# Cross-attention on eight cores: context loaded ahead of x, mask spread by a 128-row matmul into another bank, x in two halves, running maxima split in three steps

## Chip, cores and metric

The kernel runs on the 8 cores of one Trainium2 chip, one program on every core with no traffic between them. The metric is the device time in microseconds of the slowest core.

## What is computed

The reference is a cross-attention block with grouped keys, a residual and a layer norm, on x of 4 x 512 x 512, a context of 4 x 64 x 512 and a mask of 4 x 1 x 512 x 64 that is all zeros in the inputs (the kernel adds it all the same):

```python
q = hidden_state @ Wq + bq                      # 32 heads of 16
k = encoder_hidden_state @ Wk + bk              # 8 heads of 16
v = encoder_hidden_state @ Wv + bv
scores = jnp.einsum('bkgld,bksd->bkgls', q, k) * scale
scores = scores + encoder_attention_mask[:, :, None, :, :]
attn = jax.nn.softmax(scores, axis=-1)
out = jnp.einsum('bkgls,bksd->bkgld', attn, v)  # then back to (b, l, 512)
out = out @ Wo + bo
x = out + hidden_state
return (x - mu) * jax.lax.rsqrt(var + EPS) * gamma + beta
```

Everything is float32.

## The kernel before

Each core takes 256 tokens (half a batch) and all 32 heads. The 512 query columns are four chunks c = 0..3 of 128 (8 heads each), and the contraction over 512 is four slices k = 0..3 of 128. All float32 matmuls are issued as two instructions each in the trace (so one `queries(c)`, four slices, shows as x8). Every engine has its own program written out in the order in which it runs, and semaphores tie them together.

**SyncE** (L208 on) issues every load, in this order: mask_s (64 KB), x_top (384 KB, the slices 0 to 2 of x transposed), x_low_wq (384 KB, slice 3 of x beside the weights of query chunk 0), ctx_wk (392 KB, context beside Wk and small constants), wq chunk 1, wv, wq chunks 2 and 3 (256 KB each), then x for the residual, bo, Wo in two halves, gamma and beta. They all run in one queue, so the sum of the sizes ahead of a transfer says how much must move before it.

**TensorE** (L378 to L418) first opens six banks with matmuls of zeros (`zero_bank`, L370), spreads the mask over the four groups (`spread_mask`, L258: a matmul of 32 rows and 512 columns into bank ps_o), runs four more matmuls of zeros (`keep_busy(X_WAIT, ...)`), and then `queries(0)` (L292, into ps_w), `keys` (L243, into ps_o), `queries(1)` slices 0 and 1, `repeat_keys` (L252), `queries(1)` slices 2 and 3, `scores(0)` (L304), `values` (L267), `queries(2)` slices 0 and 1, `turn_values` (L275), `scores(1)`, `shift(0)` (L316: adds minus the maximum to the scores), the rest of the queries, and then chunk by chunk outputs (L339), turning (L348) and the projection (L361 to L367).

`queries(0)` waits for both parts of x. `keys` waits for ctx_wk and for `mask_kept`, since ScalarE must have copied the spread mask (L467) out of bank ps_o. `repeat_keys` waits for VectorE's kt (L572), `scores(c)` for VectorE's key blocks (L514), ScalarE's biased queries (L427) and the placed mask (L457).

**VectorE** takes, for each chunk, the block maxima of the scores (`peaks`, L523), forms the maximum over the two halves of the context and writes it as three bfloat16 parts whose sum is the float32 value (`max_parts`, L551 to L557, five instructions: the maximum is formed once in float32 and once rounded, and the rest after the first part also twice), and turns the rows (L559). `shift(c)` on TensorE waits for that. The block ends with the layer norm of two tiles of 128 tokens.

**ScalarE** runs the exponentials, copies the mask into the score banks and adds the biases. Its program begins with a small exponential (L465), for which its function table is loaded. **GpSimd** makes the picking matrices (L638 to L642), adds bo to x and makes the low parts of Wo.

Of the kernel before, what the change touches and what calls it, by code (L numbers as in the profile page):

```python
# [16 lines left out]
ALU = mybir.AluOpType  # L17
ACT = mybir.ActivationFunctionType
# [12 lines left out]
NK = D // P  # L31
# [8 lines left out]
SIDES = (slice(0, P // 2), slice(P // 2, P))  # L40
SCALE = 0.25
PARTS = 3
X_WAIT = 4

# [7 lines left out]
E_ALL = E_VHEAD + GRP  # L52


def cross_attention(nc, mask_s, x_top, x_low_wq, ctx_wk, wv, wq, wo, x_n, bo, gamma_beta, out):
    with ExitStack() as ctx:
        def sb(name, shape, dt=F32):
            return ctx.enter_context(nc.sbuf_tensor(name, shape, dt))
# [4 lines left out]
        def sem(name):  # L63
            return ctx.enter_context(nc.semaphore(name))

        mask_s_sb = sb("mask_s_sb", [HALF, 2 * T])
        mask_sb = sb("mask_sb", [P, 2 * T])
        x_top_sb = sb("x_top_sb", [P, NK - 1, T])
        x_low_wq_sb = sb("x_low_wq_sb", [P, T + NK * P])
        ctx_wk_raw = sb("ctx_wk_raw", [P, NK * (S + P) + E_ALL])  # L70
        ctx_wk_sb = ctx_wk_raw[:, 0:NK * (S + P)].rearrange("p (k n) -> p k n", k=NK)
        early_sb = ctx_wk_raw[:, NK * (S + P):NK * (S + P) + E_ALL]
        wv_sb = sb("wv_sb", [P, NK, P])
        wq_sb = sb("wq_sb", [P, NC - 1, NK, P])
        wq_first = x_low_wq_sb[:, T:T + NK * P].rearrange("p (k n) -> p k n", k=NK)
        ones = sb("ones", [P, D])
        mask_pick = sb("mask_pick", [HALF, P])
        ident = sb("ident", [P, P])
        wo_raw = sb("wo_raw", [P, NC, D])
        wo_hi = sb("wo_hi", [P, NC - 1, D], F32R)  # L80
# [10 lines left out]
        queries_t = sb("queries_t", [P, NC, T])  # L91

        half_max = sb("half_max", [P, QPC, 2, NB])
        tok_max = sb("tok_max", [P, QPC, NB])
        max_rest = sb("max_rest", [P, QPC, NB])
        max_cols = sb("max_cols", [P, NB, BLK], BF16)
        max_rows = sb("max_rows", [P, NC, T], BF16)
        zeros = sb("zeros", [P, 2], BF16)
        probs = sb("probs", [P, NC, QPC, 2, T])
# [95 lines left out]
        def query_bank(c):  # L195
            return (ps_w[:], ps_y[:, 0, :], ps_w[:], ps_o[:])[c]
# [2 lines left out]
            return ps_y[:, 1, c * S:(c + 1) * S]  # L199

        def x_rows(k):
            return x_low_wq_sb[:, 0:T] if k == NK - 1 else x_top_sb[:, k, :]

        def rows_of(q):
            return slice(q * P // 2, (q + 1) * P // 2)

        @block.sync
        def _(sp):  # L208
            sp.dma_start(mask_s_sb[:], mask_s).then_inc(mask_in, 16)
            sp.dma_start(x_top_sb[:], x_top).then_inc(x_top_in, 16)  # L210
            sp.dma_start(x_low_wq_sb[:], x_low_wq).then_inc(x_low_in, 16)
            sp.dma_start(ctx_wk_raw[:], ctx_wk).then_inc(ctx_in, 16)
            sp.dma_start(wq_sb[:, 0], wq[0]).then_inc(wq_in[0], 16)
            sp.dma_start(wv_sb[:], wv).then_inc(wv_in, 16)
            for c in range(2, NC):
                sp.dma_start(wq_sb[:, c - 1], wq[c - 1]).then_inc(wq_in[c - 1], 16)
            sp.dma_start(res[:], x_n).then_inc(res_in, 16)
            sp.dma_start(bo_sb[:], bo.rearrange("(o n) -> o n", o=1).broadcast_to([P, D])).then_inc(bo_in, 16)
            for h in range(2):
                cs = slice(h * NC // 2, (h + 1) * NC // 2)  # L220
                sp.dma_start(wo_raw[:, cs, :], wo[:, cs, :]).then_inc(wo_in[h], 16)
            sp.dma_start(gamma_beta_sb[:], gamma_beta.rearrange("(o v) n -> o v n", o=1).broadcast_to([P, 2, D])).then_inc(gamma_beta_in, 16)

            sp.wait_ge(y_ready, 1)
            sp.dma_start(out[0], y[:, 0, :]).then_inc(stored[0], 16)
            for p in range(2):
                cols = slice(p * D // 2, (p + 1) * D // 2)
                sp.wait_ge(y_ready, 2 + p)
                sp.dma_start(out[1, :, cols], y[:, 1, cols]).then_inc(stored[1 + p], 16)
            for n in range(3):  # L230
                sp.wait_ge(stored[n], 16)

        @block.tensor
        def _(pe):
            mm = nc.tensor.matmul

            def keys():

                pe.wait_ge(ctx_in, 16)
                pe.wait_ge(mask_kept, 1)  # L240
                for k in range(NK):
                    for side in SIDES:
                        last = mm(ps_o[side, 0:S], ctx_wk_sb[:, k, S + side.start:S + side.stop], ctx_wk_sb[:, k, 0:S], start=k == 0, stop=k == NK - 1)  # L243
                last.then_inc(kt_done, 1)
# [9 lines left out]

            def spread_mask():
                pe.wait_ge(mask_in, 16)
                pe.wait_ge(mask_pick_ready, 1)
                mm(ps_o[:], mask_pick[:], mask_s_sb[:], start=True, stop=True).then_inc(mask_spread, 1)  # L258

            def values():  # L260

# [15 lines left out]

            def queries(c, ks=range(NK)):
                if c == 0:
                    pe.wait_ge(x_top_in, 16)  # L280
                    pe.wait_ge(x_low_in, 16)
                else:
                    pe.wait_ge(wq_in[c - 1], 16)
                weights = wq_first if c == 0 else wq_sb[:, c - 1]
                if c == 2:

                    pe.wait_ge(queries_added, 1)
                if c == 3:
# [84 lines left out]
            def keep_busy(n, bank):  # L373
                for _ in range(n):
                    zero_bank(bank)
# [5 lines left out]
                for q in range(QPC):  # L381
                    zero_bank(ps_s[:, c, q, :]).then_inc(s_opened, 1)
            spread_mask()
            keep_busy(X_WAIT, ps_w[:])
            queries(0)
            keys()
            queries(1, (0, 1))
            repeat_keys()
            queries(1, (2, 3))
            scores(0)  # L390
            values()
            queries(2, (0, 1))
            turn_values()
# [28 lines left out]
        def _(act):  # L422
            go = nc.scalar.activation

            def add_queries(c):
                act.wait_ge(queries_done, c + 1)
                go(queries_t[:, c, :], query_bank(c)[:, 0:T], ACT.Identity, bias=early_sb[:, E_BQ + c:E_BQ + c + 1]).then_inc(queries_added, 1)  # L427
# [45 lines left out]
            add_queries(0)  # L473
            for q in range(QPC):
                go(neg_pick[:, q, :].rearrange("p (g s) -> p g s", g=GRP),
                   early_sb[:, E_VHEAD:E_VHEAD + GRP].rearrange("p (g s) -> p g s", s=1).broadcast_to([P, GRP, HALF]),
                   ACT.Copy, scale=early_sb[:, E_NEG + q:E_NEG + q + 1]).then_inc(neg_pick_ready, 1)

            act.wait_ge(vt_done, 1)
            go(vt_rep[:].rearrange("p h (g s) -> p h g s", g=GRP),  # L480
               ps_o[:, 0:S].rearrange("p (h o s) -> p h o s", h=2, o=1).broadcast_to([P, 2, GRP, HALF]),
# [26 lines left out]
        def _(dve):  # L508
# [120 lines left out]
        def _(pool):  # L629
            gp = nc.gpsimd  # L630

            def wo_low(c):
# [98 lines left out]
```

## Time and profile before

| | us |
|---|---|
| median of 2 runs | 45.87 (45.18 and 46.57) |
| the profiled execution's own time | 44.6 |
| its span (first to last instruction, slowest core) | 42.9 |
| spans of the eight cores | 41.7 to 42.9 |
| busy in the span: TensorE | 35.4 (83%) |
| VectorE | 21.4 (50%) |
| ScalarE | 18.8 (44%) |
| GpSimd | 9.4 (22%) |
| first busy moment of the layer norm's last tile (L598) | 37.9 |

Times in the profile count from the span's start. A matmul's duration in the trace includes its way through the array, so of matmuls in a row the distance between starts is what one costs. The profiled execution is 1.7 us longer than its span.

### The profile page before, as it was taken

To read this page: it belongs to the slowest core of one execution; us is meant where nothing else is said; L and a number is where in the kernel's file an instruction comes from. 1 tells how busy PE (TensorE), PEld (TensorE's weight loads), DVE (VectorE), ACT (ScalarE), POOL (GpSimd) and SP (SyncE) were. 2 spreads that over 40 slices of the span, in tenths; PEclk is the share of its full clock that TensorE was granted. 3 is DMA by queue.
4 is the path that set the end of the run, shared out by engine and by line. 5 is a ranking of instruction groups with operands and counts; after the bars stand their busy time and mean duration, and the time that the engine had idled before them with its cause. 6 is when DMAs were issued, how large, how long until landed. Compare 5 with 4: busy or idle time off the path is not lost.

```text
span 42.9 us, 798 instructions; the slowest of 8 cores (41.7 to 42.9 us)
## 1 busy us (share of the span) xinstructions
PE 35.4 (83%) x292; PEld 22.3 (52%) x292; DVE 21.4 (50%) x65; ACT 18.8 (44%) x40; POOL 9.4 (22%) x16
## 2 busy tenths in 40 slices
PE   1999999699999999999999959998999999900000
PEld 1224021676867677588766815785788748200000
DVE  1500000000207569899505999999629209999800
ACT  2910059900810016999799925499760202000000
POOL 2570000020000000000299009205980000505000
PEclk9999999999999999999999999999999999999955
DMA  0259999999992269992000000000000000006061
GB/s 0 61 92 321 258 160 266 237 302 346 371 204 80 94 241 399 420 394 96 8 0 15 0 0 0 0 15 0 0 8 0 0 0 0 0 0 245 0 208 36
DMA packets 2211, 5.23 MB, mean 122 GB/s; under 512 B 256, under 2 KB 512, under 8 KB 2208
## 3 DMA queue, kind: packets, MB, share of 16 engines
q1 hardware_dynamic: 2208, 5.19, 39.6%
q8 instruction: 2, 0.03, 0.3%
q14 instruction: 1, 0.01, 0.1%
HBM read 4.66 MB, written 0.52 MB: 121 GB/s over the span
## 4 chain that ended last, share of the span: by engine, by line
PE 49%; DVE 23%; DMA 14%; issue 3%; SPq 2%; DVEq 1%
DMA x_low_wq_sb<-x_low_wq 14%; PE ps_w L292 11%; PE ps_s L304 8%; DVE half_max L523 6%; PE ps_y L292 5%; PE ps_o L292 4%; PE ps_s L316 4%; DVE stats L598 3%; DVE centred L607 3%; DVE y L615 3%; PE ps_y L365 3%; PE ps_y L367 2%; PE ps_y L366 2%; PE ps_y L361 2%; PE ps_o L339 1%
## 5 line engine op out<-in xcount | busy, mean ns | idle before, releaser
L523 DVE TRANSPOSE_TENSOR_REDUCE half_max<-ps_s 128x16 f32<-128x512 f32 x8 | 5.2, 694 | 2.8 <-PE ps_s L304 2.7
L572 DVE TENSOR_SCALAR kt<-ps_o,ctx_wk_raw 128x64 f32<-128x64 f32 x1 | 0.3, 283 | 9.9 <-PE ps_o L243 9.9
L648 POOL TENSOR_TENSOR res<-res,bo_sb 128x512 f32<-128x512 f32 x2 | 2.5, 1268 | 11.8 <-DVE max_rows L559 11.8
L438 ACT ACTIVATE probs<-ps_s 128x512 f32<-128x512 f32 x8 | 4.3, 594 | 1.2 <-PE ps_s L316 1.2
L634 POOL TENSOR_TENSOR wo_lo<-wo_raw,wo_hi 128x512 fp32r<-128x512 f32 x3 | 3.8, 1277 | 4.5 <-ACT wo_hi L461 2.4
L304 PE MATMUL ps_s<-queries_t,k_blk 64*128 64x256 f32 x32 | 4.5, 401 | 0.0
L457 ACT ACTIVATE ps_s<-mask_sb 128x512 f32<-128x512 f32 x8 | 4.4, 598 | 0.1
L304 PEld LDWEIGHTS ps_s<-queries_t,k_blk 64*128 64x128 f32 x32 | 2.8, 186 | 1.2 <-issue 0.8
L316 PE MATMUL ps_s<-max_rows,neg_pick 128*128 128x512 bf16 x8 | 2.4, 381 | 0.8 <-DVE max_rows L559 0.8
L292 PE MATMUL ps_w<-x_top_sb,x_low_wq_sb 128*128 128x256 f32 x6 | 2.5, 587 | 0.4 <-DMA x_low_wq_sb<-x_low_wq 0.4
L365 PE MATMUL ps_y<-wo_hi,o_hi 128*128 128x512 f32 x6 | 2.7, 454 | 0.0
L292 PEld LDWEIGHTS ps_w<-x_top_sb,x_low_wq_sb 128*128 128x128 f32 x6 | 1.8, 321 | 1.6 <-issue 1.2
L666 POOL TENSOR_TENSOR rstd<-var_eps,neg_half 128x1 f32<-128x1 f32 x2 | 1.1, 560 | 6.5 <-DVE var_eps L604 6.5
L367 PE MATMUL ps_y<-wo_hi,o_lo 128*128 128x512 f32 x6 | 2.4, 397 | 0.0
L366 PE MATMUL ps_y<-wo_lo,o_hi 128*128 128x512 f32 x6 | 2.4, 394 | 0.0
L598 DVE BATCH_NORM_STATS2 stats<-ps_y 128x6 f32<-128x512 f32 x2 | 1.4, 696 | 1.8 <-PE ps_y L361 1.8
L480 ACT ACTIVATE vt_rep<-ps_o,ctx_wk_raw 128x256 f32<-128x256 f32 x1 | 0.5, 474 | 3.9 <-PE ps_o L267 3.9
L467 ACT ACTIVATE mask_sb<-ps_o 128x512 f32<-128x512 f32 x1 | 0.6, 597 | 3.4 <-PE ps_o L258 3.4
L514 DVE TENSOR_TENSOR k_blk<-ps_y,ctx_wk_raw 128x256 f32<-128x256 f32 x4 | 1.4, 417 | 1.3 <-PE ps_y L252 1.3
L258 PE MATMUL ps_o<-mask_s_sb,mask_pick 32*128 32x512 f32 x2 | 2.1, 1136 | 0.0
L361 PE MATMUL ps_y<-wo_raw,o_last 128*128 128x512 f32 x4 | 2.0, 591 | 0.0
L427 ACT ACTIVATE queries_t<-ps_w,ctx_wk_raw 128x256 f32<-128x256 f32 x2 | 0.9, 474 | 2.3 <-PE ps_w L292 2.3
(91 smaller groups left out, 65.6 us busy)
## 6 DMA issues: line engine op xcount, KB each, us to landing
wo_raw<-wo SPq DMA_DIRECT2D x2, 512.0 KB, 12.4
wq_sb<-wq SPq DMA_DIRECT2D x3, 256.0 KB, 8.2
res<-x_n SPq DMA_DIRECT2D x1, 512.0 KB, 10.7
gamma_beta_sb<-gamma_beta SPq DMA_DIRECT2D x1, 512.0 KB, 13.1
ctx_wk_raw<-ctx_wk SPq DMA_DIRECT2D x1, 392.0 KB, 6.8
x_top_sb<-x_top SPq DMA_DIRECT2D x1, 384.0 KB, 3.8
x_low_wq_sb<-x_low_wq SPq DMA_DIRECT2D x1, 384.0 KB, 6.0
wv_sb<-wv SPq DMA_DIRECT2D x1, 256.0 KB, 8.4
```

The lines of the kernel that those rows point to most:

```text
L292: last = mm(query_bank(c)[:, 0:T], weights[:, k, :], x_rows(k), start=k == 0 and c != 1, stop=k == NK - 1, skip_group_check=True)
L304: last = mm(ps_s[:, c % 2, q, half * T:(half + 1) * T], k_blk[r, c, half, :], queries_t[r, c, :], start=False, stop=half == 1, skip_group_ ...
L316: mm(ps_s[:, c % 2, q, :].rearrange("p (h n) -> p h n", h=2), neg_pick[:, q, :], rows, start=False, stop=True, skip_group_check=True).then ...
L361: mm(ps_y[:, t, :], o_last[:, t * P:(t + 1) * P], wo_raw[:, c, :], start=False, stop=True, skip_group_check=True).then_inc(y_done, 1)
L365: mm(ps_y[:, t, :], oh, wo_hi[:, c, :], start=False, stop=False, skip_group_check=True)
L366: mm(ps_y[:, t, :], oh, wo_lo[:, c, :], start=False, stop=False, skip_group_check=True)
L367: mm(ps_y[:, t, :], ol, wo_hi[:, c, :], start=False, stop=False, skip_group_check=True)
L438: go(probs[:, c, q].rearrange("p h n -> p (h n)"), ps_s[:, c % 2, q, :], ACT.Exp).then_inc(exp_done, 1)
L457: go(ps_s[:, c % 2, q, :], mask_sb[:], ACT.Copy).then_inc(mask_placed, 1)
L523: v.tensor_reduce(half_max[:, q], ps_s[:, c % 2, q, :].rearrange("p (h n r) -> p h n r", h=2, r=BLK), AX.X, ALU.max, apply_transpose=True) ...
L598: v.bn_stats(stats[:, t, :], ps_y[:, t, :]).then_inc(stats_done, 1)
L634: gp.tensor_tensor(wo_lo[:, c, :], wo_raw[:, c, :], wo_hi[:, c, :].bitcast(F32), ALU.subtract).then_inc(wo_lo_ready, 1)
```

## The change

- **Loads.** ctx_wk goes first on SyncE's queue. Then comes wq_x_top (512 KB: the weights of query chunk 0 beside slices 0 and 1 of x), then x_low (256 KB, slices 2 and 3). The rest follows as before. The mask's load is issued by ScalarE, ahead of its first function.
- **Mask.** The mask's tile has 128 rows instead of 32; VectorE sets rows 32 to 127 to zero in two instructions at the start, and the picking matrix has 128 rows. The matmul writes bank ps_w instead of ps_o.
- **Order on TensorE.** After the mask: one matmul of zeros, `keys`, one of zeros, `repeat_keys`, one of zeros, `queries(0)` (now with the wait for the mask's copy and for x_top ahead of it, and the wait for x_low between slices 1 and 2), `queries(1)` slices 0 and 1, `scores(0)`, `queries(1)` slices 2 and 3, `values`, and on as before.
- **Maxima.** The tile of the parts is float32, and its upper 16 bits are read as the bfloat16 part. The maximum is formed once, and each following part is what lies below the upper half of the one before: three instructions instead of five. The turn reads every second 16-bit element.
- **ScalarE** makes `neg_pick` ahead of `add_queries(0)`.

```diff
-X_WAIT = 4
-        mask_s_sb = sb("mask_s_sb", [HALF, 2 * T])
+        mask_s_sb = sb("mask_s_sb", [P, 2 * T])
-        x_top_sb = sb("x_top_sb", [P, NK - 1, T])
-        x_low_wq_sb = sb("x_low_wq_sb", [P, T + NK * P])
+        wq_x_top_sb = sb("wq_x_top_sb", [P, NK * P + NK // 2 * T])
+        x_low_sb = sb("x_low_sb", [P, NK // 2, T])
-        mask_pick = sb("mask_pick", [HALF, P])
+        mask_pick = sb("mask_pick", [P, P])
-        tok_max = sb("tok_max", [P, QPC, NB])
-        max_rest = sb("max_rest", [P, QPC, NB])
-        max_cols = sb("max_cols", [P, NB, BLK], BF16)
+        max_cols = sb("max_cols", [P, NB, BLK])
+        max_tops = max_cols[:].rearrange("p n e -> p (n e)").bitcast(BF16).rearrange("p (n e h) -> p n e h", e=BLK, h=2)[:, :, :, 1]
...
-            sp.dma_start(mask_s_sb[:], mask_s).then_inc(mask_in, 16)
-            sp.dma_start(x_top_sb[:], x_top).then_inc(x_top_in, 16)
-            sp.dma_start(x_low_wq_sb[:], x_low_wq).then_inc(x_low_in, 16)
             sp.dma_start(ctx_wk_raw[:], ctx_wk).then_inc(ctx_in, 16)
+            sp.dma_start(wq_x_top_sb[:], wq_x_top).then_inc(x_top_in, 16)
+            sp.dma_start(x_low_sb[:], x_low).then_inc(x_low_in, 16)
...
                 pe.wait_ge(ctx_in, 16)
-                pe.wait_ge(mask_kept, 1)
...
                 pe.wait_ge(mask_in, 16)
+                pe.wait_ge(mask_rest_zeroed, 2)
                 pe.wait_ge(mask_pick_ready, 1)
-                mm(ps_o[:], mask_pick[:], mask_s_sb[:], start=True, stop=True).then_inc(mask_spread, 1)
+                mm(ps_w[:], mask_pick[:], mask_s_sb[:], start=True, stop=True).then_inc(mask_spread, 1)
...
                 if c == 0:
+                    pe.wait_ge(mask_kept, 1)
                     pe.wait_ge(x_top_in, 16)
-                    pe.wait_ge(x_low_in, 16)
...
                 for k in ks:
+                    if c == 0 and k == NK // 2:
+                        pe.wait_ge(x_low_in, 16)
...
             spread_mask()
-            keep_busy(X_WAIT, ps_w[:])
+            keep_busy(1, ps_y[:, 0, :])
+            keys()
+            keep_busy(1, ps_y[:, 0, :])
+            repeat_keys()
+            keep_busy(1, ps_y[:, 0, :])
             queries(0)
-            keys()
             queries(1, (0, 1))
-            repeat_keys()
+            scores(0)
             queries(1, (2, 3))
-            scores(0)
             values()
...
+            act.dma_start(mask_s_sb[0:HALF, :], mask_s).then_inc(mask_in, 16)
             act.wait_ge(eps_set, 1)
             go(table[:], eps[:], ACT.Exp)
             act.wait_ge(mask_spread, 1)
-            go(mask_sb[:], ps_o[:], ACT.Copy).then_inc(mask_kept, 1)
+            go(mask_sb[:], ps_w[:], ACT.Copy).then_inc(mask_kept, 1)
...
-                v.tensor_tensor(tok_max[:], half_max[:, :, 0, :], half_max[:, :, 1, :], ALU.max)
                 v.tensor_tensor(cols[:, :, :, 0], half_max[:, :, 0, :], half_max[:, :, 1, :], ALU.max).then_inc(max_top_done, 1)
                 dve.wait_ge(max_top_done, c + 1)
-                v.tensor_tensor(max_rest[:], tok_max[:], cols[:, :, :, 0], ALU.subtract)
-                v.tensor_tensor(cols[:, :, :, 1], tok_max[:], cols[:, :, :, 0], ALU.subtract).then_inc(max_mid_done, 1)
+                v.tensor_tensor(cols[:, :, :, 1], cols[:, :, :, 0], tops[:, :, :, 0], ALU.subtract).then_inc(max_mid_done, 1)
                 dve.wait_ge(max_mid_done, c + 1)
-                v.tensor_tensor(cols[:, :, :, 2], max_rest[:], cols[:, :, :, 1], ALU.subtract).then_inc(max_low_done, 1)
+                v.tensor_tensor(cols[:, :, :, 2], cols[:, :, :, 1], tops[:, :, :, 1], ALU.subtract).then_inc(max_low_done, 1)
                 dve.wait_ge(max_low_done, c + 1)
-                v.transpose(max_rows[:, c, :], max_cols[:].rearrange("p n e -> p (n e)")).then_inc(max_ready, 1)
+                v.transpose(max_rows[:, c, :], max_tops.rearrange("p n e -> p (n e)")).then_inc(max_ready, 1)
...
+            for rest in (slice(HALF, 2 * HALF), slice(2 * HALF, P)):
+                v.memset(mask_s_sb[rest, :], 0.0).then_inc(mask_rest_zeroed, 1)
             v.memset(max_cols[:], 0.0).then_inc(zeroed, 1)
```

## Rows read from the trace of the kernel before

**Rows 1.** The profile's page: head, TensorE and its clock in 40 slices
```profile
span 42.9 us, 798 instructions; the slowest of 8 cores (41.7 to 42.9 us)
...
PE   1999999699999999999999959998999999900000
...
PEclk9999999999999999999999999999999999999955
```
**Rows 2.** The chain of work that ended last, core 3: start us, us, what
```profile
0.80 0.39 SPq L209
...
1.70 6.02 DMA x_low_wq_sb<-x_low_wq
...
7.86 2.96 PE ps_w L292 x8
10.82 0.62 PE ps_o L243 x16
11.44 1.06 PE ps_y L292 x4
12.50 0.61 PE ps_y L252 x16
...
18.25 0.59 PE ps_s L316 x2
...
19.70 1.73 PE ps_o L292 x8
```
**Rows 3.** Timeline around the maxima of chunk 2, and shifts 2 and 3
```profile
24.30 0.18 DVE L551 TENSOR_TENSOR tok_max<-half_max 128x16 f32<-128x16 f32 x1
...
24.40 0.22 DVE L552 TENSOR_TENSOR max_cols<-half_max 128x16 bf16<-128x16 f32 x1
...
25.02 0.23 DVE L557 TENSOR_TENSOR max_cols<-max_rest,max_cols 128x16 bf16<-128x16 f32 x1
25.28 0.45 DVE L559 STREAM_TRANSPOSE max_rows<-max_cols 128x256 bf16<-128x256 bf16 x1
...
25.78 0.61 PE L316 MATMUL ps_s<-max_rows,neg_pick 128*128 128x512 bf16 x2 [0.58 <-DVE max_rows L559]
...
29.13 0.60 PE L316 MATMUL ps_s<-max_rows,neg_pick 128*128 128x512 bf16 x2 [0.18 <-DVE max_rows L559]
```
**Rows 4.** DMA issues of core 3: size of one, us from issue to landing
```profile
ctx_wk_raw<-ctx_wk SPq DMA_DIRECT2D x1, 392.0 KB, 6.8
x_top_sb<-x_top SPq DMA_DIRECT2D x1, 384.0 KB, 3.8
x_low_wq_sb<-x_low_wq SPq DMA_DIRECT2D x1, 384.0 KB, 6.0
...
mask_s_sb<-mask_s SPq DMA_DIRECT2D x1, 64.0 KB, 1.8
```
**Rows 5.** The same view of core 2
```profile
ctx_wk_raw<-ctx_wk SPq DMA_DIRECT2D x1, 392.0 KB, 7.5
```
**Rows 6.** Instructions on tile wq_sb, core 3: landing of its three loads
```profile
DMA to landing us min/median/max: 7.5/8.2/8.4
```
**Rows 7.** Timeline of TensorE, core 3, ahead of x
```profile
3.62 2.07 PE L258 MATMUL ps_o<-mask_s_sb,mask_pick 32*128 32x512 f32 x2
5.62 1.89 PE L370 MATMUL ps_w<-zeros 128*128 128x512 bf16 x4
```
**Rows 8.** The same stretch on core 5
```profile
3.62 1.43 PE L258 MATMUL ps_o<-mask_s_sb,mask_pick 32*128 32x512 f32 x2
```
**Rows 9.** Timeline of core 3: table load, memset, key bias
```profile
0.79 1.28 ACT L465 ACT_TABLE_LOAD   x1 [0.79 <-PEq L724]
...
1.00 0.48 DVE L567 MEMSET ones<- 128x512 f32 x1
...
11.56 0.28 DVE L572 TENSOR_SCALAR kt<-ps_o,ctx_wk_raw 128x64 f32<-128x64 f32 x1 [9.92 <-PE ps_o L243]
```
**Rows 10.** The page's costliest groups: block maxima with a turn
```profile
L523 DVE TRANSPOSE_TENSOR_REDUCE half_max<-ps_s 128x16 f32<-128x512 f32 x8 | 5.2, 694 | 2.8 <-PE ps_s L304 2.7
```

More of the change, by code:

```diff
@@ L52, with cross_attention @@
 E_ALL = E_VHEAD + GRP
-def cross_attention(nc, mask_s, x_top, x_low_wq, ctx_wk, wv, wq, wo, x_n, bo, gamma_beta, out):
+def cross_attention(nc, mask_s, wq_x_top, x_low, ctx_wk, wv, wq, wo, x_n, bo, gamma_beta, out):
     with ExitStack() as ctx:
@@ L74, in cross_attention @@
         wq_sb = sb("wq_sb", [P, NC - 1, NK, P])
-        wq_first = x_low_wq_sb[:, T:T + NK * P].rearrange("p (k n) -> p k n", k=NK)
+        x_top_sb = wq_x_top_sb[:, NK * P:].rearrange("p (k n) -> p k n", k=NK // 2)
+        wq_first = wq_x_top_sb[:, 0:NK * P].rearrange("p (k n) -> p k n", k=NK)
         ones = sb("ones", [P, D])
-        mask_pick = sb("mask_pick", [HALF, P])
+        mask_pick = sb("mask_pick", [P, P])
         ident = sb("ident", [P, P])
@@ L132, in cross_attention @@
         ident_ready = sem("ident_ready")
+        mask_rest_zeroed = sem("mask_rest_zeroed")
         mask_spread = sem("mask_spread")
@@ L201, in x_rows @@
         def x_rows(k):
-            return x_low_wq_sb[:, 0:T] if k == NK - 1 else x_top_sb[:, k, :]
+            return x_top_sb[:, k, :] if k < NK // 2 else x_low_sb[:, k - NK // 2, :]
         def rows_of(q):
@@ L472, in _ @@
             act.wait_ge(ctx_in, 16)
-            add_queries(0)
             for q in range(QPC):
@@ L477, in _ @@
                    ACT.Copy, scale=early_sb[:, E_NEG + q:E_NEG + q + 1]).then_inc(neg_pick_ready, 1)
+            add_queries(0)
             act.wait_ge(vt_done, 1)
@@ L548, in max_parts @@
                 cols = max_cols[:, :, 0:PARTS * QPC].rearrange("p n (q e) -> p q n e", e=PARTS)
+                tops = max_tops[:, :, 0:PARTS * QPC].rearrange("p n (q e) -> p q n e", e=PARTS)
                 dve.wait_ge(half_max_done, QPC * (c + 1))
-                v.tensor_tensor(tok_max[:], half_max[:, :, 0, :], half_max[:, :, 1, :], ALU.max)
                 v.tensor_tensor(cols[:, :, :, 0], half_max[:, :, 0, :], half_max[:, :, 1, :], ALU.max).then_inc(max_top_done, 1)
                 dve.wait_ge(max_top_done, c + 1)
-                v.tensor_tensor(max_rest[:], tok_max[:], cols[:, :, :, 0], ALU.subtract)
-                v.tensor_tensor(cols[:, :, :, 1], tok_max[:], cols[:, :, :, 0], ALU.subtract).then_inc(max_mid_done, 1)
+                v.tensor_tensor(cols[:, :, :, 1], cols[:, :, :, 0], tops[:, :, :, 0], ALU.subtract).then_inc(max_mid_done, 1)
                 dve.wait_ge(max_mid_done, c + 1)
-                v.tensor_tensor(cols[:, :, :, 2], max_rest[:], cols[:, :, :, 1], ALU.subtract).then_inc(max_low_done, 1)
+                v.tensor_tensor(cols[:, :, :, 2], cols[:, :, :, 1], tops[:, :, :, 1], ALU.subtract).then_inc(max_low_done, 1)
                 dve.wait_ge(max_low_done, c + 1)
-                v.transpose(max_rows[:, c, :], max_cols[:].rearrange("p n e -> p (n e)")).then_inc(max_ready, 1)
+                v.transpose(max_rows[:, c, :], max_tops.rearrange("p n e -> p (n e)")).then_inc(max_ready, 1)
             def o_low(c):
@@ L637, in _ @@
             pool.wait_ge(ones_set, 1)
-            gp.affine_select(mask_pick[:].rearrange("p (g s) -> p g s", g=GRP), ones[0:HALF, 0:P].rearrange("p (g s) -> p g s", g=GRP),
+            gp.affine_select(mask_pick[:].rearrange("p (g s) -> p g s", g=GRP), ones[:, 0:P].rearrange("p (g s) -> p g s", g=GRP),
                              [[0, GRP], [-1, HALF]], ALU.is_equal, 0.0, base=0, channel_multiplier=1).then_inc(mask_pick_ready, 1)
@@ L716 @@
             "mask_s": mask[b, 0, at:at + T].T.reshape(2, HALF, T).transpose(1, 0, 2).reshape(HALF, 2 * T),
-            "x_top": x_t[:, :NK - 1],
-            "x_low_wq": np.concatenate([x_t[:, NK - 1], flat(wq[0])], axis=1),
+            "wq_x_top": np.concatenate([flat(wq[0]), flat(x_t[:, :NK // 2])], axis=1),
+            "x_low": x_t[:, NK // 2:],
             "ctx_wk": np.concatenate([flat(np.concatenate([context[b].T.reshape(NK, P, S).transpose(1, 0, 2), wk], axis=2)), early], axis=1),
```

## The prediction

> **What bounds the kernel now.** I read the page first, then the chain of waits, and last the timeline of the first 18 us. The page gives a span of 42.9 us on the slowest core, core 3; the fastest ends at 41.7 [rows 1]. The chain of core 3 says where its time goes [rows 2]: a transfer (x_low_wq, issued at 1.70, landed at 7.72), and from 7.86 to 18.25 nothing but TensorE: eight matmuls of queries(0) in 2.96 us, keys 0.62, half of queries(1) 1.06, repeat_keys 0.61, and so on to shift(0) at 18.25. Later two stretches of the chain are VectorE's maxima: TensorE stands still for 0.58 us ahead of shift(2) and for 0.18 ahead of shift(3), and each time the turned maxima release it [rows 3]. So three things can shorten the kernel: earlier queries, less TensorE work between x and shift(0), and fewer VectorE instructions at the maxima of chunks 2 and 3.
>
> The queries can't start before their bytes. SyncE issues a load every 0.45 us or so (0.80 the mask, 1.70 the third [rows 2], so 1.24 x_top, 2.17 ctx_wk, 2.64 wq chunk 1). With the sizes summed in the queue's order, x_top is complete after 448 KB and landed at 1.24 + 3.8 = 5.0; x_low_wq after 832 KB, at 1.70 + 6.0 = 7.7; ctx_wk after 1224 KB, at 2.17 + 6.8 = 9.0 on core 3 [rows 4] and at 2.17 + 7.5 = 9.7 on core 2 [rows 5]; wq chunk 1 after 1480 KB, at 2.64 + 7.5 = 10.1, taking the shortest of the three for the first [rows 6].
>
> **TensorE's clock at the start.** The page's clock row is full from the first slice [rows 1], but the pace is not: four matmuls of zeros with 512 columns take 1.89 us on core 3 [rows 7], 0.43 us each, which is 1.2 GHz, while shift's pair of the same width takes 0.60 in all [rows 3]. On core 3 the mask's pair takes 2.07 us and the zeros behind it are still slow [rows 7]; on core 5 the pair takes 1.43 [rows 8], so there the clock reached 2.4 GHz during the mask. On core 3 it rose only within queries(0): its eight matmuls take 2.96 us, and the eight of queries(3) 1.73 [rows 2]. That is 1.2 us of the chain spent on a slow clock.
>
> **The change, part by part.**
>
> *Loads.* Behind the change ctx_wk is first, wq_x_top is complete after 968 KB (the mask's 64 counted) and x_low after 1224 KB, the same sum after which ctx_wk landed before. For ctx_wk I take what 448 KB took, 5.0. For wq_x_top I go between 832 KB at 7.7 and 1224 at 9.0: 7.7 + 136/392 x 1.3 = 8.15, sooner on a core whose x came sooner. For x_low it is 9.0 to 9.7 [rows 4, 5], less up to 0.44 for the one issue that no longer stands ahead. On the slowest of eight cores I take 9.4.
>
> *TensorE ahead of x.* The mask's pair stays at 3.62 to 5.62. Then zeros to 6.05, keys 0.6 to 0.9, the wait for kt (0.12 us from the last key matmul at 11.44 [rows 2] to 11.56 and 0.28 for itself [rows 9], 0.45 with the semaphore), repeat_keys 0.6 to 0.9, zeros: ready for queries(0) at 7.9 at the full clock, 8.5 at the low one. Slices 0 and 1 cost 0.86 (half of 1.73) and end by 9.0, at worst by 9.4. So keys and repeat_keys, 0.62 + 0.61 us of the chain, are hidden under the transfers of x. Were x there at 7.7 as before, that cover would be gone, and these 1.23 us would be back.
>
> *Queries(0).* x_low at 9.4, 0.14 to the first matmul (7.72 to 7.86 before), 0.86 for slices 2 and 3: it ends at 10.4, before at 10.82 [rows 2]. x is complete 1.7 us later and the end is 0.4 earlier, since half of the work is done by then and none is left for the low clock. Wq chunk 1 (10.1) is late for nothing, by a small margin.
>
> *From there to shift(0).* Before it is 18.25 - 11.44 = 6.81 us from the start of queries(1), with repeat_keys within [rows 2]. The order of the rest changes, its sum doesn't: 6.81 - 0.61 = 6.20. Scores(0) now comes one half of queries(1), 0.86 us, behind queries(0), and needs ScalarE's bias, which starts 0.1 behind queries(0) and takes some 0.5: covered, and late next if the half were gone. Neg_pick goes ahead of that bias into time in which ScalarE waits for x. Values and queries(2) want wv and wq chunk 2 at 13 us or later; they land in the queue's order before the last of wq, whose longest landing is 8.4 from an issue at some 4.4, 12.8 [rows 6]. Shift(0): 10.4 + 6.2 = 16.6 for 18.25, a gain of 1.65. On the cores that end a microsecond sooner the gain is smaller, as x came to them sooner before.
>
> *Mask.* Another bank lets keys run without the mask's copy. ScalarE's issue of the load costs it 0.4 us, in time in which it waits. Two memsets of 512 columns, 0.48 each by that of ones, end near 2.5 [rows 9], and the transfer took 1.8 from its issue at 0.80 [rows 2, 4]: both are ready a microsecond ahead of 3.62. A 128-row pair is not in the trace. It can't cost less than half of 2.07, as if at the full clock, and I see no reason for more than 2.07 [rows 7]; either end is hidden, I take 2.0, the row it is nearest to. What it may do besides is to the clock. On the seven cores other than core 5 the clock was still low when the mask's pair ended, and what TensorE had done until then was six matmuls of zeros on 128 rows and two on 32; on core 5 it rose early in the pair. I take it that the 32-row pair holds the clock down and that with 128 rows it is up before keys end. The range keeps the other end.
>
> *Maxima.* A chunk takes 25.28 - 24.30 = 0.98 us ahead of the turn: two distances of 0.10 (L551 to L552) and three of 0.26 (L557 to L559) [rows 3]. The two short ones go, 0.20 per chunk. For chunks 0 and 1 other matmuls cover them. For chunks 2 and 3 VectorE's chain carries it: shift(2) 0.20 earlier, shift(3) 0.20 more (TensorE, 0.18 early there, moves with shift(2)): 0.38. The turn of every second 16-bit element isn't in the trace. The same turn packed takes 0.45 [rows 3]; the high end is the 0.69 of a turn with maximum over 512 elements [rows 10], the low end half of that, 0.35. I take 0.45, the same operation on as many elements. At the high end the 0.38 gained becomes 0.1 lost.
>
> *The sum.* 44.6 - 1.65 - 0.38 = 42.6 us for a profiled execution (span 40.9), 4.5% less. The profiled execution lies 1.3 us below the median of the two runs (45.87) and 0.6 below the lower one (45.18); 4.5% off these gives 43.8 and 43.1. I say 43.5.
>
> **The rivals.**
>
> *The clock stays low for longer (the slower one).* Between 5.6 and 8 us the change puts keys, a wait of 0.45, repeat_keys and a wait for x in the place of zeros. For it: the clock was still low on seven cores with TensorE at work since the first slices [rows 1, 7]. Against: core 3 stood idle for 0.35 us ahead of x (5.62 + 1.89 to 7.86) and rose all the same. Price: slices 2 and 3 of queries(0) cost 0.86 more, and slices 0 and 1 end 0.2 later: 42.6 + 1.0 = 43.6 if the clock rises right behind queries(0), no more than 2% off. If it is low through half of queries(1) (0.86) and scores(0) (1.06) too, 45.6; with the other half, 46.4, by the median 47.5. The point that decides is the start of queries(1). The Trainium skill, "TensorE: Matmul & The Clock Gate", section "Part 1: The HAM clock gate", says that activity releases the throttle and idleness restores it. By that rule the three matmuls of zeros that go and the waits that come are this risk; the trace agrees that the slow pace is at the start.
>
> *x lands later than I think.* If x_low lands at 10.2, queries(0) ends at 11.2 and the front gains 0.85: 43.4, by the runs 44.3. For it: the 9.7 of core 2 [rows 5] and a mask that moves beside it; against: the same bytes in the same queue, issued sooner.
>
> *The mask is late.* If ScalarE's table load (1.28 us at 0.79 [rows 9]) stands ahead of the issue, the mask lands at 2.07 + 1.8 = 3.9; if it shares the engines with ctx_wk besides, at 4.6. TensorE is ready for x 0.3 to 1.0 later, at up to 9.5 with a low clock, and slices 2 and 3 start at up to 10.3: 0.0 to 0.8 lost, 43.0 in the middle, by the runs 43.9. The Trainium skill, "DMA: Bandwidth & Descriptors", section "Rules for kernel authors", says that loads issued from several engines share the same 16 DMA engines and interleave; by that rule the second part of this rival holds. Before, the mask had the queue's head to itself.
>
> *The maxima gain nothing.* A turn of 0.69 takes the 0.38 back: 43.1, by the runs 44.0.
>
> **How the numbers follow.** Forecast 0.60; x later 0.13; clock up right behind queries(0) 0.11; clock low beyond scores(0) 0.06; late mask 0.06; dear turn 0.04. Low end: x_low at 8.6, but then wq chunk 1 at 10.0 binds, shift(0) at 16.2, 42.2, by the lower run 42.7, less some scatter: 42.3. High end: the clock that rises behind queries(0), 43.6, by the median 44.9, or late x with a late mask: 45.2. What a measurement of this kernel can tell from no change is about 2%. Faster by more: forecast, late mask, dear turn and most of late x, 0.80; within 2%: the low clock that ends in time and the rest, 0.14; slower: 0.06.
>
> **What would show it.** Right: keys and repeat_keys ahead of the first matmul of queries(0), with waits for kt and for x between; slices 2 and 3 of queries(0) 0.14 behind x_low, at 8.8 to 9.5, and at the pace of queries(3); shift(0) at 16.2 to 16.7; three instructions and 0.78 us ahead of L559's turn, and the turn at 0.45; spans of 40.2 to 41. Wrong: queries(0) at half pace, x_low behind 10, scores(0) waiting for ScalarE, shift(2) and shift(3) waiting as long as before.

## The result and the profile after

The changed kernel took 43.95 us (median of 12 runs, 43.34 to 44.74), the kernel before 44.98 in 10 runs (44.59 to 46.57). The ratio is 0.975, with a 95% interval of 0.970 to 0.980. Ratios here and below compare fast executions alone and leave out those in which some cores fell behind the others, so they can differ from the ratio of the medians, and in experiment 10 this leaves one execution of the version, in experiment 3 two. The time is inside the range of the prediction (42.3 to 45.2), and the kernel is faster as forecast, but by little more than half of the forecast 4.5%. The median of the two runs that the forecast started from (45.87) lay 0.9 us above that of the ten.

The gain is uneven over the cores. The view of the cores of the profiled execution, which took 44.46 us and so is one of the longer ones of the twelve:

```profile
core 0: 41.1 us, clock 0.969
core 1: 39.6 us, clock 0.979
core 2: 40.5 us, clock 0.959
core 3: 42.7 us, clock 0.979
core 4: 39.8 us, clock 0.988
core 5: 40.4 us, clock 0.973
core 6: 40.0 us, clock 0.999
core 7: 41.8 us, clock 0.981
```

Before, the eight lay between 41.7 and 42.9 [rows 1]. Now six lie between 39.6 and 41.1, near the 40.2 to 41 of the forecast, and core 3 still needs 42.7. The spread is no accident of this execution: in every run of this kernel the fastest core ends at 39.3 to 39.9 and the slowest at 41.6 to 43.0. Between the two profiled executions the mean core gained 1.4 us and the slowest 0.2; the medians of all runs differ by 1.0, so the 0.2 is this pair's and not the worth of the change. The chain of waits of core 3 (start, us, what) shows why:

```profile
0.79 4.93 DMA mask_s_sb<-mask_s
5.72 0.04 issue
5.76 2.08 PE ps_w L257 x2
7.84 0.43 PE ps_y L371
8.26 1.05 PE ps_o L241 x16
...
9.87 0.82 PE ps_y L250 x16
...
11.01 1.73 PE ps_w L293 x8
```

The timeline of TensorE on this core gives the wait:

```profile
5.76 2.08 PE L257 MATMUL ps_w<-mask_s_sb,mask_pick 128*128 128x512 f32 x2 [2.07 <-DMA mask_s_sb<-mask_s]
```

Where x_low_wq stood before [rows 2], the mask stands now. It lands 4.9 us after its issue; the same load took 1.8 at the head of SyncE's queue [rows 4]. The DMA issues of core 3 (size, us to landing):

```profile
wq_x_top_sb<-wq_x_top SPq DMA_DIRECT2D x1, 512.0 KB, 6.6
...
ctx_wk_raw<-ctx_wk SPq DMA_DIRECT2D x1, 392.0 KB, 5.5
x_low_sb<-x_low SPq DMA_DIRECT2D x1, 256.0 KB, 7.0
...
mask_s_sb<-mask_s ACTq DMA_DIRECT2D x1, 64.0 KB, 4.9
```

x is complete at 1.69 + 7.0 = 8.7, and queries(0) begins at 10.85: x no longer sets anything here. The mask's landing on the eight cores is 3.0 to 4.9 us after the issue, that is at 3.8 to 5.7, and TensorE is ready for it at 5.76 - 2.07 = 3.7. The timeline shows that the issue itself is in time, with the table load behind it and not ahead:

```profile
0.79 0.41 ACTq L467 DMA_DIRECT2D mask_s_sb<-mask_s  x1
...
1.23 1.28 ACT L469 ACT_TABLE_LOAD   x1 [1.23 <-PEq L729]
```

On a core where the mask was only 0.34 us late, queries(0) came as drawn up. Timeline of TensorE, core 1:

```profile
4.03 1.13 PE L257 MATMUL ps_w<-mask_s_sb,mask_pick 128*128 128x512 f32 x2 [0.34 <-DMA mask_s_sb<-mask_s]
...
7.65 1.10 PE L293 MATMUL ps_w<-wq_x_top_sb 128*128 128x256 f32 x4
8.59 1.03 PE L293 MATMUL ps_w<-x_low_sb,wq_x_top_sb 128*128 128x256 f32 x4
```

The mask's pair takes 1.13 instead of 2.07 [rows 7] and queries(0) 1.81 us (7.65 to the start of queries(1) at 9.46) instead of 2.96 [rows 2]: the clock is at 2.4 GHz. It was so before the pair began, here and on cores 0 and 5 (1.14 and 1.12 us for the pair), behind the six matmuls of zeros and a wait for the mask; so on these three cores it is not the 128 rows that brought it up. On cores 2, 3, 6 and 7 the pair took 2.07 to 2.08. Shift(0) comes at 15.50 here, at 18.62 on core 3.

The maxima, from the timeline of core 5 (chunk 2):

```profile
22.38 0.19 DVE L556 TENSOR_TENSOR max_cols<-half_max 128x16 f32<-128x16 f32 x1
22.61 0.19 DVE L558 TENSOR_TENSOR max_cols<-max_cols 128x16 f32<-128x16 f32 x1
22.83 0.19 DVE L560 TENSOR_TENSOR max_cols<-max_cols 128x16 f32<-128x16 f32 x1
23.05 0.45 DVE L562 STREAM_TRANSPOSE max_rows<-max_cols 128x256 bf16<-128x256 bf16 x1
...
23.56 0.60 PE L317 MATMUL ps_s<-max_rows,neg_pick 128*128 128x512 bf16 x2 [0.27 <-DVE max_rows L562]
...
26.66 0.60 PE L317 MATMUL ps_s<-max_rows,neg_pick 128*128 128x512 bf16 x2
```

Three instructions take 0.67 us where five took 0.98 [rows 3], and the turn of every second element costs what the packed one did. TensorE still waits ahead of shift(2), 0.27 instead of 0.58, and no longer ahead of shift(3).

### The profile page after: what moved, and what is told of

The parts are those of the page before. It is cut to its first block, busy times and chain, and to the rows that moved or that the text cites. A ratio compares the mean times of both kernels' runs of the same rounds, so it can differ in the third digit from the quotient of the medians.

```text
span 42.7 us, 788 instructions; the slowest of 8 cores (39.6 to 42.7 us)
## 1 busy us (share of the span) xinstructions
PE 34.1 (80%) x291; PEld 22.2 (52%) x291; DVE 21.3 (50%) x59; ACT 18.8 (44%) x40; POOL 9.4 (22%) x16
## 4 chain that ended last, share of the span: by engine, by line
PE 63%; DVE 16%; DMA 12%; issue 1%; DVEq 1%
DMA mask_s_sb<-mask_s 12%; PE ps_w L293 9%; PE ps_s L305 8%; PE ps_s L317 5%; PE ps_w L257 5%; PE ps_y L293 5%; PE ps_o L293 4%; PE ps_s L340 4%; DVE stats L603 3%; DVE centred L612 3%; DVE half_max L527 3%; PE ps_y L371 3%; DVE y L620 3%; PE ps_y L366 3%; PE ps_w L340 3%; PE ps_o L241 2%
## 5 line engine op out<-in xcount | busy, mean ns | idle before, releaser
L257 PE MATMUL ps_w<-mask_s_sb,mask_pick 128*128 128x512 f32 x2 | 2.1, 1142 | 2.1 <-DMA mask_s_sb<-mask_s 2.1
L371 PE MATMUL ps_y<-zeros 128*128 128x512 bf16 x5 | 2.7, 575 | 0.9 <-POOL zeros L641 0.9
L471 ACT ACTIVATE mask_sb<-ps_w 128x512 f32<-128x512 f32 x1 | 0.6, 597 | 5.1 <-PE ps_w L257 5.1
L257 PEld LDWEIGHTS ps_w<-mask_s_sb,mask_pick 128*128 128x128 f32 x2 | 0.5, 310 | 3.0 <-DMA mask_s_sb<-mask_s 3.0
L371 PE MATMUL ps_s<-zeros 128*128 128x512 bf16 x4 | 1.9, 634 | 0.0
L340 PE MATMUL ps_o<-v_blk,probs 128*64 128x68 f32 x48 | 1.9, 227 | 0.0
```

The lines of the kernel that those rows point to most:

```text
L257: mm(ps_w[:], mask_pick[:], mask_s_sb[:], start=True, stop=True).then_inc(mask_spread, 1)
L340: last = mm(bank[side, at:at + GRP * VW], probs[:, c, q, half, t * P + side.start:t * P + side.stop], v_blk[:, QPC * c + q, half].rearrang ...
L371: return mm(bank, zeros[:, 0:1].broadcast_to([P, P]), zeros[:, 0:1].broadcast_to([P, D]), start=True, stop=True, skip_group_check=True)
```

## The experiments

Theory A: the late mask took the missing half of the gain, through the slowest core. Rivals: B, the transfers of x set the slowest core; C, the clock does, and with it the number of rows of the mask's matmul. The ratios of the experiments are to the kernel before on the same chip.

**1. The mask first on SyncE's queue**, all else as changed.

```diff
+            sp.dma_start(mask_s_sb[0:HALF, :], mask_s).then_inc(mask_in, 16)
             sp.dma_start(ctx_wk_raw[:], ctx_wk).then_inc(ctx_in, 16)
...
-            act.dma_start(mask_s_sb[0:HALF, :], mask_s).then_inc(mask_in, 16)
```

> The changed kernel with the mask's load back at the head of SyncE's queue, ahead of the context. Theory A (the late mask takes back half of the gain): in the changed kernel the mask landed 3.0 to 4.9 us after its issue and TensorE stood up to 2.07 us before its matmul; here it lands 1.8 us after issue on every core, the mask's pair starts at 3.6 everywhere, and the slowest core is then set by x. Ratio to before 0.955 to 0.965 against 0.975 for the change. Rival B (the transfers of x set the slowest core): x is issued 0.45 us later here, so the ratio is 0.975 to 0.985. Either way the spread between cores tells: A says the spans lie within 1.5 us of each other and not 3.

Measured: 42.56 us, ratio 0.943 (0.932 to 0.953), more gain than the 0.955 to 0.965 expected. The mask lands after 1.8 to 2.2 us on all cores (the first line is from core 3), and the spans lie within 0.9 us:

```profile
mask_s_sb<-mask_s SPq DMA_DIRECT2D x1, 64.0 KB, 1.8
...
core 1: 40.8 us, clock 0.977
...
core 3: 39.9 us, clock 0.991
```

The slowest core, core 1, is now the one that waits for x:

```profile
3.48 1.71 PE L258 MATMUL ps_w<-mask_s_sb,mask_pick 128*128 128x512 f32 x2
...
8.58 1.10 PE L294 MATMUL ps_w<-wq_x_top_sb 128*128 128x256 f32 x4 [0.99 <-DMA wq_x_top_sb<-wq_x_top]
```

A holds and B falls: though x is issued 0.45 us later, the kernel is 3% faster. Shift(0) comes at 15.65 to 16.45 (16.6 was forecast for the slowest). The mask now has both the head of the queue and an issue 0.4 us ahead of the context; which of the two it needs, no run here separates.

**2. The maxima alone**, in the kernel before (the hunk of `max_parts` and its tiles, nothing else).

> The kernel before with only the maxima split in three steps. By the forecast it gains 0.38 us (shift(2) 0.20 earlier, shift(3) 0.38), a ratio of 0.991, and the turn of every second 16-bit element takes 0.45 us as the packed one. Rival: the chain at the maxima is covered by something else once it is shorter, ratio 0.998 to 1.002.

Measured: a median of 45.33 beside 45.40, too scattered for a ratio. In the trace the stretch from the start of shift(0) to the end of the span is 24.1 to 24.3 us on all eight cores, where it was 24.6 to 24.9 in the kernel before. So the gain is there, 0.5 us behind shift(0), and the median doesn't resolve it.

**3. The front alone**: the changed kernel with five-step maxima.

> The changed kernel with the maxima in five steps as before. If both edits add up, the ratio is that of the change plus that of the maxima: 0.975 + 0.009 = 0.984. If the maxima are worth nothing: 0.975.

Measured: 44.08 us, ratio 0.973 (0.952 to 0.994): it separates neither case. The trace does: from shift(0) to the end 24.6 to 24.8 us on all eight cores, as before the change. The slowest core is again the one with the latest mask (4.3 us after issue, its pair at 5.14, span 42.5).

**4. The changed kernel with a 32-row mask matmul.**

```diff
-        mask_s_sb = sb("mask_s_sb", [P, 2 * T])
+        mask_s_sb = sb("mask_s_sb", [HALF, 2 * T])
-        mask_pick = sb("mask_pick", [P, P])
+        mask_pick = sb("mask_pick", [HALF, P])
...
-                pe.wait_ge(mask_rest_zeroed, 2)
...
-            for rest in (slice(HALF, 2 * HALF), slice(2 * HALF, P)):
-                v.memset(mask_s_sb[rest, :], 0.0).then_inc(mask_rest_zeroed, 1)
```

> The changed kernel with the mask's matmul on 32 rows as before (no memsets), still in bank ps_w and on ScalarE's queue. Theory C (the 128-row pair is what lets the clock rise): more cores run keys and queries(0) at 1.2 GHz, queries(0) takes up to 3.4 us for 1.73 on some cores, ratio 0.985 to 1.0. Theory A (only the mask's arrival matters): 0.972 to 0.978, as the change.

Measured: 45.39 us, ratio 1.006 (0.997 to 1.016), a little beyond the 0.985 to 1.0 of theory C. The whole gain is gone. On seven of eight cores keys and repeat_keys run slow, and on four queries(0) too; core 7:

```profile
4.94 2.07 PE L256 MATMUL ps_w<-mask_s_sb,mask_pick 32*128 32x512 f32 x2 [1.26 <-DMA mask_s_sb<-mask_s]
...
7.48 1.12 PE L241 MATMUL ps_o<-ctx_wk_raw 128*64 128x64 f32 x16
...
10.62 1.91 PE L292 MATMUL ps_w<-wq_x_top_sb 128*128 128x256 f32 x4
```

C holds beside A: with its late mask and without the 128 rows this change would be worth nothing.

**5. Mask first, five-step maxima** (experiments 1 and 3 together).

> The kernel with the mask first on SyncE's queue and the maxima in five steps as before. The spread of its runs is small, so the maxima can be timed here. In the traces three steps save 0.31 us per chunk, and from shift(0) to the end 0.55 us on every core (24.63 before, 24.08 behind the change). If that carries to the end: ratio 0.943 + 0.012 = 0.955, median 43.1. If the maxima are covered without a late core: 0.943.

Measured: 43.57 us, ratio 0.968 (0.954 to 0.982), against 0.943 with three steps (0.932 to 0.953). Three steps are worth more than nothing. By the ratios it is 1 us, by the traces 0.5 (24.6 to 24.8 us from shift(0) to the end, against 24.05 to 24.5). In the trace the rest lies ahead of shift(0) and has nothing to do with the maxima: on the slowest core, core 5, queries(1) waited for its weights, and shift(0) came at 17.12.

```profile
10.97 1.13 PE L295 MATMUL ps_y<-wq_x_top_sb,wq_sb 128*128 128x256 f32 x4 [1.10 <-DMA wq_sb<-wq]
```

**6. Mask first, 32-row matmul** (experiments 1 and 4 together): the pair at 3.62 with no idle time ahead.

> The kernel with the mask first on SyncE's queue and its matmul on 32 rows. With the mask on ScalarE's queue the 32-row pair cost 3% (1.006 against 0.975), but there TensorE also stood idle ahead of it. If the 32 rows by themselves hold the clock down: keys and repeat_keys take 1.12 us each at 1.2 GHz on most cores, and queries(0) and (1) run slow on some: ratio 0.965 to 0.985. If it was the idle time with them: 0.943 to 0.950.

Measured: 44.15 us, ratio 0.982 (0.967 to 0.996), with 128 rows 0.943. On six cores the pair takes 2.07 us and keys behind it 1.12; core 4:

```profile
6.16 1.12 PE L242 MATMUL ps_o<-ctx_wk_raw 128*64 128x64 f32 x16
...
7.84 1.12 PE L251 MATMUL ps_y<-kt,pick 128*64 128x64 f32 x16
```

So the 32 rows hold the clock down without a late mask too, though not on every core: on cores 5 and 6 the clock was up early in the pair or ahead of it (1.21 and 1.14 us).

**7. The mask on ScalarE's queue, its matmul behind keys.**

```diff
-            spread_mask()
-            keep_busy(1, ps_y[:, 0, :])
-            keys()
-            keep_busy(1, ps_y[:, 0, :])
-            repeat_keys()
+            keep_busy(2, ps_y[:, 0, :])
+            keys()
+            spread_mask()
+            repeat_keys()
```

> The changed kernel, the mask still on ScalarE's queue, but its matmul moved behind keys (and two matmuls of zeros ahead of keys), where TensorE waits for kt anyway. Theory A: the mask, at 3.9 to 5.7, gates nothing then, and the ratio comes near that of the mask first, 0.943 to 0.955. Rival: TensorE waits for the context (4.3 to 6.3) in its place, the clock falls behind, and the ratio stays at 0.965 to 0.98.

Measured: a median of 44.78 beside 45.16, too scattered for a ratio, but less gain than either case had. The trace shows the rival's wait, and its low clock on one core. Six cores end at 39.3 to 40.8 us, four of these sooner than any core of experiment 1. But the context comes at 4.2 to 6.7, and on core 5 (span 43.7) the clock was low behind that wait and stayed low through the first half of queries(0):

```profile
6.48 1.12 PE L241 MATMUL ps_o<-ctx_wk_raw 128*64 128x64 f32 x16 [1.94 <-DMA ctx_wk_raw<-ctx_wk]
...
10.99 1.81 PE L293 MATMUL ps_w<-wq_x_top_sb 128*128 128x256 f32 x4
```

Core 3 waited even longer, 2.17 us, and ran keys at the full pace, so the length of the wait alone doesn't decide.

**8. The kernel before with only the mask's issue moved to ScalarE.**

> The kernel before with only the mask's issue moved to ScalarE's queue; x_top is then first on SyncE's. Theory A: the mask lands 3.0 us or more after its issue beside x_top, TensorE's mask pair and the zeros behind it start up to 2 us late; queries(0) starts behind them instead of behind x, by up to a microsecond on the slowest core: ratio 1.00 to 1.02, though x comes 0.45 sooner. Rival (the mask shares nothing of weight): x 0.45 sooner, ratio 0.985 to 0.99.

Measured: 45.27 us, ratio 1.000 (0.993 to 1.007). The mask lands 2.9 to 4.1 us after its issue, its pair starts at 3.71 to 4.90 instead of 3.62, and queries(0) at up to 8.58 instead of 7.86. What x gains by an earlier issue is lost in this way: moving the mask off the queue is worth nothing there either.

**9. The kernel before with only the 128-row mask matmul.**

```diff
-        mask_s_sb = sb("mask_s_sb", [HALF, 2 * T])
+        mask_s_sb = sb("mask_s_sb", [P, 2 * T])
-        mask_pick = sb("mask_pick", [HALF, P])
+        mask_pick = sb("mask_pick", [P, P])
...
+                pe.wait_ge(mask_rest_zeroed, 2)
                 pe.wait_ge(mask_pick_ready, 1)
                 mm(ps_o[:], mask_pick[:], mask_s_sb[:], start=True, stop=True).then_inc(mask_spread, 1)
...
+            for rest in (slice(HALF, 2 * HALF), slice(2 * HALF, P)):
+                v.memset(mask_s_sb[rest, :], 0.0).then_inc(mask_rest_zeroed, 1)
```

> The kernel before with only the mask's matmul on 128 rows (its tile's rest set to zero, the picking matrix of 128 rows; bank, queue and order as before). If the 32-row pair is what holds the clock down, queries(0) runs at 2.4 GHz from its start on all cores, 1.73 us instead of 1.9 to 3.0, and then waits for ctx_wk at 9.0 to 9.7: shift(0) at 16.9 to 17.4 on all cores instead of 17.0 to 18.3. Ratio 0.975 to 0.985. If the rise behind the 128-row pair needs the change's other parts: 0.995 to 1.005.

Measured: 44.41 us, ratio 0.956 (0.945 to 0.966), more gain than the 0.975 to 0.985 expected; the kernel before had 46.70 on this chip, and 45.0 to 45.4 in the other comparisons. In the trace the first six matmuls of queries(0) take 1.53 us on all eight cores (1.5 to 2.5 before), and shift(0) comes at 16.95 to 17.63, on three cores a little behind the 17.4 expected. Core 7:

```profile
3.48 1.91 PE L260 MATMUL ps_o<-mask_s_sb,mask_pick 128*128 128x512 f32 x2
...
8.03 1.53 PE L294 MATMUL ps_w<-x_top_sb,x_low_wq_sb 128*128 128x256 f32 x6 [1.05 <-DMA x_low_wq_sb<-x_low_wq]
```

Of the parts put into the kernel before (experiments 2, 8 and 9) this small one did most. How much is less sure than the interval says. On this chip the cores of the kernel before ended at 41.8 to 45.2 us, and no trace of them was kept, so why it was slower here stays open; beside its medians elsewhere 44.41 is 1 to 2% less, which is what the trace of shift(0) suggests.

**10. Mask first, without the three matmuls of zeros.**

> The kernel with the mask first on SyncE's queue, without the three matmuls of zeros between mask, keys, repeat_keys and queries(0). They cover waits only. If the clock needs them: keys or repeat_keys at 1.12 us on more cores than the 1 or 2 of eight seen with them, ratio 0.955 or more. If 128-row work without a long gap suffices: ratio 0.940 to 0.950 and queries(0) where it was, since x binds.

Measured: 44.74 us, ratio 0.963 (0.949 to 0.977), on the chip of experiment 9 and with the same doubt on its size. The clock had risen and fell again. Core 3:

```profile
6.66 0.69 PE L242 MATMUL ps_o<-ctx_wk_raw 128*64 128x64 f32 x16 [1.26 <-DMA ctx_wk_raw<-ctx_wk]
7.90 0.69 PE L251 MATMUL ps_y<-kt,pick 128*64 128x64 f32 x16 [0.56 <-DVE kt L574]
8.88 1.79 PE L294 MATMUL ps_w<-wq_x_top_sb 128*128 128x256 f32 x4 [0.30 <-DMA wq_x_top_sb<-wq_x_top]
10.46 1.91 PE L294 MATMUL ps_w<-x_low_sb,wq_x_top_sb 128*128 128x256 f32 x4
```

Keys run at the full pace (0.69), queries(0) at half. The windows of the same core (stretch, its length, busy time of each engine, then the granted clock, DMA share, GB/s) show the fall in the granted clock too, to 0.50, that is 1.2 GHz:

```profile
6.60:7.30 0.70, 0.64 (x16) 0.55 (x16) 0.00 (x0) 0.70 (x3) 0.30 (x1) 1.00 0.98 263
8.90:10.50 1.60, 1.60 (x5) 1.30 (x6) 1.14 (x4) 0.00 (x0) 0.00 (x0) 0.58 0.83 291
10.50:12.10 1.60, 1.60 (x5) 1.31 (x4) 0.00 (x0) 0.00 (x0) 0.00 (x0) 0.50 1.16 378
```

Ahead of the fall TensorE had stood idle for 1.26, 0.56 and 0.30 us. Queries(0) ran slow in part on three cores of eight, in experiment 1 on none. Each count is from one execution.

**11. Mask first, 128 rows, three-step maxima, but the context behind x and TensorE's order as before.**

> The kernel with the mask first, its matmul on 128 rows and three-step maxima, but the context behind x on the queue and TensorE's order as before: four matmuls of zeros, queries(0), keys, half of queries(1), repeat_keys, the other half, scores(0). What the order is worth by itself: keys wait for ctx_wk at 9.0 to 9.7, and keys and repeat_keys (1.23 us) are on the path again, so shift(0) comes at 16.8 to 17.3 instead of 15.7 to 16.5: ratio 0.960 to 0.970. Rival: with the clock up early the order is worth nothing, 0.943 to 0.950.

Measured: a median of 44.41 us, on the chip of experiments 9 and 10, without a ratio. Shift(0) comes at 16.4 to 18.5, so neither case as written. Four cores began queries(0) as early as 5.9 to 6.5 us, others waited for everything in turn; core 1, span 42.6:

```profile
7.67 1.10 PE L294 MATMUL ps_w<-wq_x_top_sb 128*128 128x256 f32 x4 [1.71 <-DMA wq_x_top_sb<-wq_x_top]
...
10.35 0.69 PE L242 MATMUL ps_o<-ctx_wk_raw 128*64 128x64 f32 x16 [0.71 <-DMA ctx_wk_raw<-ctx_wk]
11.73 1.13 PE L294 MATMUL ps_y<-wq_x_top_sb,wq_sb 128*128 128x256 f32 x4 [0.69 <-DMA wq_sb<-wq]
```

With the context first (experiment 1) the latest shift(0) was 16.45. The order helps the slowest core in these traces; by how much in the median stays open.

**12. Experiment 1 again**, in five rounds.

> The kernel with the mask first on SyncE's queue once more, in five rounds. The first time it gave 42.56 us and a ratio of 0.943 (0.932 to 0.953), but from four runs; the kernel before has since had a median of 46.7 in one comparison and 45.2 in another. If the version is what makes it fast, the ratio is 0.935 to 0.955 again and the runs lie within 1 us of each other; if the first four were lucky with the transfers of x, 0.96 or more.

Measured: 42.97 us, ratio 0.946 (0.938 to 0.954). The gain repeats, the narrow spread doesn't: in three runs of eight (44.44, 45.86 and 46.93 us) a single core fell behind the others, at 42.7, 44.1 and 45.2. The ratio leaves these out, the median of 42.97 does not. The profiled run is one of them; core 5 has the 42.7 where the seven others had 40.2 to 40.7:

```profile
7.08 0.69 PE L242 MATMUL ps_o<-ctx_wk_raw 128*64 128x64 f32 x16 [1.27 <-DMA ctx_wk_raw<-ctx_wk]
...
9.25 1.91 PE L294 MATMUL ps_w<-wq_x_top_sb 128*128 128x256 f32 x4
```

The context came 5.8 us after its issue, TensorE idled for 1.27 us, and the clock was down for queries(0), as in experiment 10. That is the risk left in this version; for the other two such runs no trace was kept.

## Why the prediction came out as it did

*The step that failed* is the one on the mask: "the transfer took 1.8 from its issue at 0.80: both are ready a microsecond ahead of 3.62". That 1.8 was measured at the head of the queue, ahead of x; on a second queue next to 392 KB of context it took 3.0 to 4.9, and TensorE waited up to 2.07 us. The rival "the mask is late" had the sharing right and three things wrong: its chance (0.06), its main cause (the table load stands behind the issue), and its size. It had the mask at 4.6 at the latest, and it landed at 5.7; it took up to 0.8 us as lost since x would cover the rest, and core 3 lost 2.2 us of shift(0) (18.62 against 16.45 on the slowest core of experiment 1), since the pair starts 2.3 us later, and behind it keys still run at the low clock (1.12 us for 0.69). Over the whole kernel the mask's place is worth 3.2% (0.975 against 0.943). The Trainium skill, "DMA: Bandwidth & Descriptors", section "Rules for kernel authors", has issuing engines share the same 16 DMA engines and interleave; the trace agrees in that the mask was slowed beside the context, by 1.2 to 3.1 us where I had allowed 0.7.

*The clock.* The assumption that the 32-row pair holds the clock down was right: it costs 3 to 4.5% (experiments 4, 6 and 9, the last figure with the doubt named there), more than the 1.0 us of the mildest form of the slower rival. Its other half, "with 128 rows it is up before keys end", held on six cores of eight: on cores 3 and 7 of the changed kernel keys took 1.12 us and repeat_keys was slow in part. The slower rival as priced, with queries(0) at half pace, came on no core of this kernel, but experiments 10 and 12 show the fall itself. The three matmuls of zeros that remain help: without them the clock fell on three cores of eight (experiment 10), with them on none and on one (1 and 12). The Trainium skill, "TensorE: Matmul & The Clock Gate", section "Part 1: The HAM clock gate", says that activity releases the throttle and idleness restores it; both directions are in these traces.

*The transfers of x.* The sum of bytes held: x_low landed at 7.6 to 9.5 on the eight cores, for 9.4 on the slowest. Which half binds did not. The forecast had wq_x_top at 8.15 and TensorE waiting for x_low, 1.25 later; on core 0 they landed at 8.9 and 9.5, and TensorE waited ahead of all of queries(0):

```profile
9.08 1.10 PE L293 MATMUL ps_w<-wq_x_top_sb 128*128 128x256 f32 x4 [0.57 <-DMA wq_x_top_sb<-wq_x_top]
```

On four cores of experiment 1 the same wait was 0.46 to 0.99 us; in the changed kernel only core 5 waited for x_low (0.41). Queries(0) ended near the forecast 10.4 on the slowest all the same (10.38 on core 1 of experiment 1). Keys and repeat_keys are hidden where the mask is in time, as forecast.

*From queries(1) to shift(0)* I had 6.20 us; it is 6.04 (9.46 to 15.50 on core 1).

*The maxima* were mis-sized: 0.20 us per chunk forecast, 0.31 measured, since the three instructions left stand 0.22 apart and not 0.26. From shift(0) to the end it makes 0.5 to 0.6 where I had 0.38. The turn at 0.45 was right.

*The sum.* 42.6 for a profiled execution is what experiment 1 gives (42.56), and 44.46 what the changed kernel gave. The argument priced a kernel whose mask is in time. That the forecast of 43.5 lies only 0.5 us below the 43.95 is luck: it started from a median that was 0.9 us too high, and that made up in part for the mask that it put at nothing; 4.5% off the 44.98 of ten runs is 43.0. One figure of the rivals is a slip: with the 1.3 us added as elsewhere, 46.4 is 47.7 by the median and not 47.5; nothing rests on it.

## What to carry to other kernels

A small load that gates the first work belongs at the head of the queue of the large ones, not on a second queue beside them: 64 KB took 1.8 us there and up to 4.9 here. With eight cores and no traffic between them, read a wait on every core: the time is that of the core on which the last of several transfers came late, and an edit that brings six cores 1.1 to 2.5 us can bring the slowest 0.2, as in the profiled execution here. Ahead of the first dense matmuls, ask what TensorE does from its first instruction on; a matmul on a quarter of the rows, or a run of waits (1.26, 0.56 and 0.30 us in experiment 10), can leave the next ones at half pace.

## What the runs showed of the hardware

- A float32 matmul pair of 512 columns on 32 rows takes 2.07 us at the low clock and on 128 rows 2.08 (cores 3 and 7 of the changed kernel), so the rows don't change its own cost. But behind 32 rows keys took 1.12 us on six or seven cores of eight (experiments 4 and 6), behind 128 rows more than 0.9 us on two or three (experiments 1 and 12 and the changed kernel).
- The clock row of the page is full from the first slice while the pace is 1.2 GHz [rows 1, 7]; a fall later on is shown (0.50 in experiment 10). So the row can't be read for the first microseconds, and the duration of a known matmul can.
- The clock fell on a core whose longest idle stretch was 1.26 us (core 3 of experiment 10) and on one with 1.27 us (core 5 of experiment 12); on core 3 of experiment 7 it was still up behind 2.17 us. The length of one wait doesn't decide.
- A turn that reads every second 16-bit element takes the same 0.45 us as a packed one, and a small VectorE instruction that writes float32 takes 0.19 us where one that writes bfloat16 took 0.22.
